# Attention: row sums by four pairs with eight exponential buffers, the query bound in two parts, a reordered Q prologue

### What does this kernel compute?

```python
x = x + attn(layernorm(x))        # x: 2 x 4096 x 2048
x = x + ffn(layernorm(x))         # width 7168, 8 experts of rank 32, 2 per token
# attn, for each head:
q = (x @ wq + bq); k = (x @ wk + bk); v = (x @ wv + bv)
scores = q @ k.T / sqrt(128)      # causal mask: -1e9 above the diagonal
out = softmax(scores) @ v
return concat(out) @ wo + bo
```

### Which lines change?

Row sums are issued for four pairs together (and two at a head's end), so nine rounds of a head become five groups; there are eight exponential buffers, the eighth in the place of `stA`. `q_bound` is cut in two: its VectorE part is issued at pair 3 instead of 5, and `q_root`, with the two ScalarE operations and the negated bound, at pair 7. In the prologue `q_select(0)` comes behind `q_evac(1, 0)` and `q_mm(1, 1)`, the first scores no longer wait for it, and head 1's second `q_norm` is issued at pair 2 instead of 1.

```diff
@@ -28,7 +28,7 @@
 NCK = S // CK
 TD = 512
 KBB = 1024
-NPB = 6
+NPB = 8
 NFH = NFC // 2
 GF = 4
 WSL = 2 * NCH * 128 + 3 * 256
@@ -188,7 +188,7 @@
         lhi = WC.al('lhi', [128, 512], BF16)
         llo = WC.al('llo', [128, 512], BF16)
         WC2 = Arena(nc, WC.off, SB_GLB, 'wc2')
-        p_sb = [WC2.al(f'p{i}', [128, TOWN], BF16) for i in range(NPB)]
+        p_sb = [WC2.al(f'p{i}', [128, TOWN], BF16) for i in range(NPB - 1)]
         acc_sb = [WC2.al(f'acc{i}', [128, TOWN], F32) for i in range(2)]
         rl_sb = WC2.al('rl', [128, TOWN], F32)
 
@@ -232,7 +232,10 @@
         ocf_sb = GLB.al('ocf', [128, 1], F32)
         onf_sb = GLB.al('onf', [128, 128], F32)
         sel4_sb = GLB.al('sel4', [128, NKV], F32)
+
+        st_off = (GLB.off + 31) // 32 * 32
         stA = GLB.al('stA', [128, CK], F32)
+        p_sb.append(Arena(nc, st_off, GLB.off, 'pl').al('p', [128, TOWN], BF16))
         rtok = [GLB.al(f'rtok{i}', [128, 4], F32) for i in range(2)]
         kmc = GLB.al('kmc', [128, 1 + NKV], F32)
         idb_sb = GLB.al('idb', [128, 128], BF16)
@@ -596,7 +599,7 @@
         LAG = 3
 
         q_pe, q_ev, qv_ve, nb_ve = {}, {}, {}, {}
-        qn_pe, qn_ve, qsq_ve = {}, {}, {}
+        qn_pe, qn_ve, qsq_ve, qb_tok = {}, {}, {}, {}
         s_pe, exp_sc, msk_ve, av_pe = {}, {}, {}, {}
         ring = {'n': 0, 'free': [('sc', kb_sc[(NCK - 1, NKV - 1)])] * 2}
         o_free, l_free = {}, {}
@@ -666,9 +669,13 @@
             v = P.g('vector', [
                 lambda e: e.tensor_mul(qm[:, 2:3], qm[:, 2:3], kmax[:, kv:kv + 1]),
             ], waits=[('ve', v)], inc='ve')
+            qb_tok[g] = ('ve', v)
+
+        def q_root(g):
+            qm = qmx[g % 2]
             s = P.g('scalar', [
                 lambda e: e.activation(out=qm[:, 3:4], in_=qm[:, 2:3], func=AF.Ln),
-            ], waits=[('ve', v)], inc='sc')
+            ], waits=[qb_tok[g]], inc='sc')
             s = P.g('scalar', [
                 lambda e: e.activation(out=qm[:, 3:4], in_=qm[:, 3:4], func=AF.Exp, scale=0.5),
             ], waits=[('sc', s)], inc='sc')
@@ -707,7 +714,9 @@
             r = ring_slot()
             wts = [ring['free'][r]]
             if j == 0:
-                wts += [('ve', q_ev[(h, 1)]), ('ve', qv_ve[h])]
+                wts.append(('ve', q_ev[(h, 1)]))
+            if pr['tiles'][0][1] == 0:
+                wts.append(('ve', qv_ve[h]))
 
             def mk(tile):
                 kt, src, off, n, q0, _, _ = tile
@@ -727,7 +736,7 @@
             if j == 0:
                 wts.append(('ve', nb_ve[h]))
             if n >= NPB:
-                wts.append(('pe', l_pe[(n - NPB) // 2]))
+                wts.append(('pe', l_pe[l_group(n - NPB)]))
             ps = p_sb[n % NPB]
             exp_sc[(h, j)] = P.g('scalar', [
                 lambda e: e.activation(out=ps[:, lo:hi], in_=b_s[r][:, lo:hi], func=AF.Exp,
@@ -744,7 +753,11 @@
                 msk_ve[(h, j)] = P.g('vector', [lambda e: e.tensor_mul(pv, pv, tv)],
                                      waits=[('sc', exp_sc[(h, j)]), ('dCon', d_consts)], inc='ve')
 
+
         l_pe = {}
+
+        def l_group(n):
+            return n // NPR, (n % NPR) // 4
 
         def outputs(h, j):
             kv = h // 4
@@ -771,25 +784,25 @@
                                           start=first, stop=end, skip_group_check=True)
             av_pe[(h, j)] = P.g('tensor', [mk(t, u) for u, t in enumerate(pr['tiles'])],
                                 waits=wts, inc='pe')
-            if j % 2 == 1:
-                row_sums(h, j // 2)
+            if j % 4 == 3 or j == NPR - 1:
+                row_sums(h, j // 4)
             if j == NPR - 1:
                 l_split(h)
             if j in o_ends:
                 o_evac(h, o_ends[j], av_pe[(h, j)])
 
-        def row_sums(h, rnd):
+        def row_sums(h, grp):
             def mk(jj, u):
                 kt, src, off, cols, q0, _, sel = pairs[jj]['tiles'][u]
                 g = 2 * (jj % 2) + u
                 ps = p_sb[(h * NPR + jj) % NPB]
                 return lambda e: e.matmul(b_l[32 * g:32 * g + 32, q0:q0 + cols],
                                           lsel_sb[:, 32 * sel:32 * sel + 32], ps[:, off:off + cols],
-                                          start=(rnd == 0), stop=(rnd == NPR // 2 - 1),
+                                          start=(jj < 2), stop=(jj >= NPR - 2),
                                           skip_group_check=True)
-            wts = [('ve', l_free['v'])] if rnd == 0 else []
-            l_pe[h * (NPR // 2) + rnd] = P.g('tensor', [mk(2 * rnd + jj, u) for jj in range(2) for u in range(2)],
-                                             waits=wts, inc='pe')
+            wts = [('ve', l_free['v'])] if grp == 0 else []
+            l_pe[(h, grp)] = P.g('tensor', [mk(jj, u) for jj in range(4 * grp, min(4 * grp + 4, NPR))
+                                            for u in range(2)], waits=wts, inc='pe')
 
         def o_evac(h, part, tok):
             acc = acc_sb[h % 2]
@@ -820,7 +833,7 @@
 
         def l_split(h):
             v = P.g('vector', [lambda e: e.tensor_copy(lhi, b_l[:, 0:512])],
-                    waits=[('pe', l_pe[(h + 1) * (NPR // 2) - 1])] + ([('pe', comb_rr[(h - 1, 'pe')])] if h else []),
+                    waits=[('pe', l_pe[l_group((h + 1) * NPR - 1)])] + ([('pe', comb_rr[(h - 1, 'pe')])] if h else []),
                     inc='ve')
             l_free['v'] = P.g('vector', [
                 lambda e: e.tensor_tensor(llo, b_l[:, 0:512], lhi, op=ALU.subtract),
@@ -1118,9 +1131,10 @@
         q_mm(1, 0, 0, NCH)
         q_norm(0, 1)
         q_bound(0)
-        q_select(0)
+        q_root(0)
         q_evac(1, 0)
         q_mm(1, 1, 0, NCH)
+        q_select(0)
         q_norm(1, 0)
         q_evac(1, 1)
         o_free['V'] = o_free['B'] = l_free['v'] = q_ev[(1, 1)]
@@ -1152,14 +1166,16 @@
                         q_evac(g, 1)
                 if g + 1 < NH and j == 17:
                     load_wq(g + 1)
-                if h + 1 < NH and j == (0 if h else 1):
+                if h + 1 < NH and j == (0 if h else 2):
                     q_norm(h + 1, 1)
                 if j >= LAG:
                     outputs(h, j - LAG)
                 elif h >= 1:
                     outputs(h - 1, NPR - LAG + j)
-                if h + 1 < NH and j == 5:
+                if h + 1 < NH and j == 3:
                     q_bound(h + 1)
+                if h + 1 < NH and j == 7:
+                    q_root(h + 1)
                 if h + 1 < NH and j == 13:
                     q_select(h + 1)
                 if h >= 1:
```

### Where does the old version spend its time?

The page is one execution under the profiler, slowest core; times in us unless marked ns, Lnnn a source line. Parts: engine busy times, 40 slices in busy tenths (PEclk is TensorE's granted clock), DMA queues, the critical chain, the costliest instruction groups (busy, mean ns, idle before and its releaser), DMA issues.

```text
span 2403.0 us, 32226 instructions; the slowest of 8 cores (2397.0 to 2403.0 us)
## 1 busy us (share of the span) xinstructions
PE 2341.4 (97%) x11364; PEld 1017.2 (42%) x11364; DVE 824.7 (34%) x1505; ACT 622.5 (26%) x789; POOL 78.3 (3%) x148
## 2 busy tenths in 40 slices
PE   5999999999999999999999999999999999999999
PEld 2344433333333434444444444444444444444444
DVE  2432245555554234333233332111333332333111
ACT  2444337777776322011111110000111111110000
POOL 2000000000000000000000000000000000000000
PEclk9999999999999999999999999999999999999999
DMA  9624111111255740423442236777223432244872
GB/s 161 102 36 71 19 27 19 19 19 20 60 82 101 180 135 9 94 45 63 84 84 49 51 62 130 163 165 156 45 50 74 84 72 53 44 79 81 189 153 91
DMA packets 57285, 193.46 MB, mean 81 GB/s; under 512 B 10246, under 2 KB 14854, under 8 KB 48940
## 3 DMA queue, kind: packets, MB, share of 16 engines
q0 software_dynamic: 23808, 139.99, 34.1%
q1 hardware_dynamic: 33324, 51.40, 6.7%
HBM read 306.18 MB, written 25.18 MB: 138 GB/s over the span
## 4 chain that ended last, share of the span: by engine, by line
PE 90%; DMA 4%; ACT 2%; issue 2%; DVE 1%; POOL 0%; DVEq 0%; ACTq 0%; SPq 0%; POOLq 0%
PE pq L1259 32%; PE pq L1421 15%; PE pq L720 5%; PE pq L450 5%; PE pq L768 4%; PE pq L411 4%; PE pq L1286 4%; PE pq L1271 4%; PE pq L1337 4%; PE pq L887 4%; PE pq L625 4%; DMA wkv_wv<-wv_h 2%; PE pq L786 2%; ACT wc_p L733 1%; PE pq L1075 1%
## 5 line engine op out<-in xcount | busy, mean ns | idle before, releaser
L1259 PE MATMUL pq<-dv_xln,dw_wsl 128*128 128x512 bf16 x3584 | 810.1, 379 | 0.1
L1259 PEld LDWEIGHTS pq<-dv_xln,dw_wsl 128*128 128x128 bf16 x3584 | 350.1, 98 | 424.3 <-issue 3.7
L1421 PE MATMUL pq<-dx_x2s,dw_wsl 128*128 128x512 bf16 x1792 | 390.4, 379 | 3.0 <-DVE dx_stg L1439 1.7
L733 ACT ACTIVATE wc_p<-pq,gl_nb 128x1024 bf16<-128x1024 f32 (+4 forms) x288 | 290.6, 1040 | 74.0 <-PE pq L720 63.7
L1304 ACT ACTIVATE ds_s<-pq 128x512 bf16<-128x512 f32 x112 | 66.9, 597 | 937.2 <-PE pq L1286 918.8
L1321 DVE TENSOR_TENSOR ds_x<-ds_s,pq 128x512 bf16<-128x512 bf16 x108 | 74.3, 688 | 650.3 <-PE pq L1286 639.0
L1421 PEld LDWEIGHTS pq<-dx_x2s,dw_wsl 128*128 128x128 bf16 x1792 | 174.8, 98 | 216.1 <-issue 6.2
L768 PE MATMUL pq<-wc_p,pp_V 128*128 128x512 bf16 (+3 forms) x576 | 161.1, 362 | 0.0
L1439 DVE TENSOR_TENSOR dx_stg<-pq,dx_stg 128x512 f32<-128x512 f32 x64 | 41.9, 688 | 334.0 <-PE pq L1421 142.6
L1271 PE MATMUL pq<-dp_c,dw_wsl 128*128 128x512 bf16 x448 | 133.2, 379 | 1.7 <-DVE dp_d L1085 1.7
L1286 PE MATMUL pq<-dp_d,dw_wsl 128*128 128x512 bf16 x448 | 133.1, 379 | 1.1 <-DVE xg_x L1312 1.0
(11 more groups left out here) (177 smaller groups left out, 1684.6 us busy)
## 6 DMA issues: line engine op xcount, KB each, us to landing
dw_wsl<-w_h POOLq DMA_DIRECT2D x56, 1216.0 KB, 10.2
dw_wsl<-w2b_h POOLq DMA_DIRECT2D x16, 960.0 KB, 10.7
dw_wsl<-w2a_h POOLq DMA_DIRECT2D x16, 896.0 KB, 9.8
wa_xr<-x_tiles POOLq DMA_DIRECT2D x6, 2048.0 KB, 40.4
wc_wq<-wq_h POOLq DMA_DIRECT2D x16, 512.0 KB, 5.6
dw_ev<-xo_oc SPq DMA_DIRECT2D x32, 256.0 KB, 5.6
wo_w<-wo_h POOLq DMA_DIRECT2D x16, 512.0 KB, 14.6
xres_d<-dw_ev SPq DMA_DIRECT2D x32, 256.0 KB, 6.2
```

The source lines that it names most:

```text
L733: lambda e: e.activation(out=ps[:, lo:hi], in_=b_s[r][:, lo:hi], func=AF.Exp, bias=nb[h % 2]),
L1259: ms = [(lambda hc, bank=bank, wo_=wo_: (lambda e: e.matmul(bank[:, 0:TD], w[:, wo_ + hc * 128: wo_ + (hc + 1) * 128], xln2[tt][:, hc * TD ...
L1421: ms.append((lambda j=j, t=t: (lambda e: e.matmul(banks[t][:, 0:TD], w[:, j * 128:(j + 1) * 128], x2s[:, j * 2 * TD + t * TD: j * 2 * TD + ...
```

### How long did it take before?

| what | before |
|---|---|
| three timed runs | 2755.34, 2864.87, 2406.08 us |
| the profiled execution, its own time | 2404.59 us |
| its span, slowest core | 2403.0 us |
| spans of the 8 cores | 2397.0 to 2403.0 us |
| granted TensorE clock, mean of each core | 0.996 to 0.998 |
| TensorE (PE) busy | 2341.4 us, 97% |
| VectorE (DVE) busy | 824.7 us, 34% |
| ScalarE (ACT) busy | 622.5 us, 26% |
| exponentials of attention, line 733 | 290.6 us, 288 of 1040 ns mean |
| row sums, line 786 | 576 matmuls, first at 335.1 us, last at 757.0 us |

### What was expected?

TensorE, busy 97% of the span, was taken to bound the kernel where the change acts. Gains of 8 + 10 + 3 = 21 us off 2404.59 us gave about 2383 us, range 2372 to 2397 us.

### Faster or slower?

Change in run time: -0.42%.

| what | before | after |
|---|---|---|
| median of all six runs | 2406.2 us | 2395.95 us |
| median of the undisturbed runs | 2405.92 us (4) | 2395.95 us (6) |
| ratio, 95% interval | | 0.9958 [0.9948, 0.9969] |
| profiled execution, its own time | 2404.59 us | 2397.82 us |
| its span, slowest core | 2403.0 us (core 3) | 2396.3 us (core 6) |

The change takes off 9.97 us, 0.4%, within 2%, in a direction that is clear of the measurement.

What follows compares the result with a forecast made beforehand.

Steps and rivals of the forecast that it cites:

- The stall of the scores at pair 8: Attention loop: scores wait 9.8 us for exponentials in 16 stalls; splitting the query bound removes nearly all, 8 us.
- The row sums: Attention loop: nine rounds a head become five groups, 64 changes at 0.20 us, 13 us at most, taken as 10 us.
- The terms added up: Whole kernel: gains of 8, 10 and 3 us sum to 21 us off 2404.59 us.
- The last two heads: Attention loop: row-sum saving counted alike in all 16 heads, these included, 64 changes at 0.20 us.
- The prologue: Prologue: TensorE waits 4.3 us twice for squares; moving the selection behind them gains 3 us, part returning.
- The rival, buffers freed four at a time that hold ScalarE: Attention loop: 64 groups each hold ScalarE, then TensorE, for one 1.05 us exponential: 2451 us; little weight, slower 0.02.

### Why was the prediction wrong?

The main cause of the measured outcome: the split query bound brings nearly all of it, and the joined row sums next to nothing. With the bound's split alone a head took 26.63 us and the loop from pair 8 of head 0 to the output projection 407.48 us; before it was 27.30 and 417.01 us, with the whole change 26.59 and 407.58 us. With the sums joined alone the kernel took 0.9999 [0.9989, 1.001] of the time before.

Point by point, for a forecast of 21 us less (8 + 10 + 3), where 9.97 us came and the time of 2395.95 us still lay within the range of 2372 to 2397 us, by the range's width and not because the sum was right:

- *The stall of the scores at pair 8, 8 us.* Right, and a little small: with the split alone the marked wait of 0.53 us a head went, 27.30 us fell to 26.63 us, and the loop lost 9.5 us. The trace of before already had its cause, a logarithm that stood 0.82 us waiting for VectorE ahead of an exponential.
- *The row sums, 64 joints (two rounds made one) at 0.20 us, 13 us at most, taken as 10 us.* This is the step that failed, and not in the price of a joint. A block of eight sums starts as a round of four did and lasts 0.55 us where two rounds took 0.68 us and were entered twice: 0.21 us a joint, 4 x 0.21 = 0.84 us of TensorE's work a head. What failed was to take TensorE's work for its time. Freed of the sums, TensorE reaches the next scores 1.74 us after those that had the same buffer before, while the round of that buffer takes 2.11 us: 0.75 us from the scores to the exponential, its 1.11 us, and 0.25 us to the next scores. So TensorE waits: 0.64 us a head, and some more below what the trace marks. With the sums back to two pairs a head takes 26.65 us against 26.59 us: the 10 us were 0.06 x 13 = 0.8 us in these heads. When the exponentials ran over half their columns, the marked waits went and a head took 25.82 us, 0.83 us under the head with sums by two pairs and whole exponentials; sums by two pairs with half exponentials were not run, so that this is the joints' 0.84 us is likely and not shown.
- *The terms added up.* That held: with the old bound the joined sums saved 0.07 us a head, with the split 0.06 us, and 0.07 + 0.67 = 0.74 us comes close to the 0.71 us of both. The split did not use up what the sums would have given; they gave nothing by themselves either.
- *The last two heads.* They were counted in for their joints. They project no queries, and ScalarE holds them: before, 14 exponentials ran in 14.41 us without a gap, and the stretch from pair 8 of head 13 to the output projection took 62.08 us before and 61.88 us after. With half exponentials it took 56.72 us.
- *The prologue, 3 us.* A size off: 1.14 us on core 3, 0.95 us on core 0 and 0.53 us on core 6. The first norm of head 1 no longer waits 3.21 us, but the second waits 2.16 us for its squares, behind the selection on VectorE, and the scores between wait 1.14 us for an exponential. TensorE's marked waits there were 4.35 us before and are 4.10 us after.
- *The rival, buffers freed four at a time that hold ScalarE.* It did not come: no exponential is marked as waiting for row sums. With eight buffers it could not, by the program's order: the sums that free a buffer stand on TensorE at least two steps ahead of the scores that go with its next exponential, and those it has to wait for anyway.

The 14 exponentials of a head near the end, from ScalarE's timeline of the kernel before, core 3:

```profile
721.17 14.41 ACT L733 ACTIVATE wc_p<-pq,gl_nb 128x1024 bf16<-128x1024 f32 x14
```

On the exponential's length in the buffers' round: the Trainium skill, ScalarE: Activation LUTs, in its section What ACT_TABLE_LOAD costs, gives an activation with a bias per partition about 280 ns + 0.833 ns for each element of a row, less about 93 ns back to back, which makes an estimate of 1.04 us for 1024. The trace agrees: three in 3.12 us, and 0.69 us each over 512 columns, where the page's formula has 0.71 us.

What is left open: whether the change could keep more of the joints' 0.84 us a head with another spread of the projection. The one spread that was tried moved the waits to other pairs and left a head at 26.59 us.

### What carries over to other kernels?

An engine that is 97% busy is still paced by its partner wherever a short step meets a two-buffer exchange; before work is taken out of it, compare the shortest pair of steps that is left (here 1.74 us) with the round of the buffer (here 2.11 us). If the steps get shorter than the round, the work taken out comes back as a wait, with the busy share hardly changed (97% before and after). So price a saving by what the engine will wait for next: here 0.84 us of work a head came to 0.06 us of time.

### What did the runs show of the hardware?

A block of 32-column matmuls costs 0.08 us to enter and, for four that run side by side, 0.34 us to the next ordinary matmul; the second four in the same block add only 0.55 - 0.34 = 0.21 us, about what one matmul of 512 columns takes here (two in 0.43 us). The Trainium skill, TensorEngine Tiling (Array Packing), Key Properties, says that a change of the tiling mode drains TensorE. The trace has a price that fits this, 0.21 us for each pair of changes; whether it is a drain no run here shows.

In the prologue TensorE's clock fell, before and after. The windows view of core 3 (us, then busy us and instructions of PE, PEld, DVE, ACT and POOL, then PEclk, DMA share and GB/s), first before, then after:

```profile
320.00:327.00 7.00, 3.87 (x18) 1.57 (x16) 5.21 (x12) 0.41 (x2) 0.53 (x1) 1.00 0.21 29
327.00:330.00 3.00, 1.78 (x6) 0.76 (x7) 2.03 (x4) 1.43 (x2) 0.00 (x0) 0.51 0.68 134
330.00:334.00 4.00, 4.00 (x11) 1.51 (x11) 1.48 (x5) 2.06 (x3) 0.00 (x0) 0.51 0.02 4
```

```profile
319.00:326.00 7.00, 5.62 (x27) 2.23 (x25) 4.96 (x12) 1.88 (x4) 0.53 (x1) 1.00 0.26 37
326.00:329.00 3.00, 0.84 (x4) 0.29 (x3) 2.74 (x8) 1.11 (x1) 0.00 (x0) 1.00 0.79 135
329.00:333.30 4.30, 3.73 (x12) 1.54 (x12) 0.88 (x4) 1.91 (x2) 0.00 (x0) 0.60 0.02 4
```

Before, the granted clock was 1.00 up to 327 us, where TensorE stood for 3.21 us, and 0.51, the 1.2 GHz level, in the 7 us behind it. After, the idle time lies later and in pieces of 1.14, 2.16 and 0.56 us, and the clock falls all the same, to a mean of 0.60 in the 4.3 us behind. The slow spell got later and shorter, and did not go. With marked waits of 4.35 us before and 4.10 us after, the clock may have more part in the 1.14 us gained there than the waits have; no run shows it apart.
